# An audio tower layer on one core: token products two batches ahead in the later slots, VectorE's part behind the next maximum, routing in single operations

**Profiler page.** How to read it: one execution, slowest core, us unless ns; L and a number is a source line. 1 busy time by engine, 2 the same in 40 slices (tenths; PEclk the granted TensorE clock), 3 DMA queues, 4 the chain that set the end, 5 groups by cost and what they waited for, 6 DMA issues and landing times.

```text
span 1679.3 us, 33288 instructions
## 1 busy us (share of the span) xinstructions
PE 1505.8 (90%) x10648; PEld 1177.2 (70%) x10648; DVE 1060.4 (63%) x3397; ACT 747.0 (44%) x1560; POOL 831.7 (50%) x928
## 2 busy tenths in 40 slices
PE   6698998997998988989988878899999999999997
PEld 5475575564664754755745426889999999999997
DVE  2466777686677687677776732755565555555553
ACT  1126645554565455456455541433333333333332
POOL 5315436646446457457364351355645444444444
PEclk9679999998998999999999878999999999999999
DMA  3613636636536456457266872555564554564560
GB/s 112 159 50 111 146 105 167 158 102 167 135 112 166 126 145 161 125 150 165 80 171 163 243 214 93 172 167 188 190 211 169 175 199 168 171 211 155 168 207 30
DMA packets 167548, 256.24 MB, mean 153 GB/s; under 512 B 31060, under 2 KB 98574, under 8 KB 167376
## 3 DMA queue, kind: packets, MB, share of 16 engines
q1 hardware_dynamic: 108816, 166.66, 34.4%
q10 hardware_dynamic: 34944, 50.34, 10.0%
q0 software_dynamic: 23616, 37.12, 7.8%
HBM read 173.92 MB, written 75.29 MB: 148 GB/s over the span
## 4 chain that ended last, share of the span: by engine, by line
PE 61%; issue 12%; DVE 12%; DMA 5%; ACT 4%; SPq 3%; POOL 3%; ACTq 0%; DVEq 0%; POOLq 0%
PE yb L1540 14%; PE l1b L1524 14%; PE pab L1360 9%; PE pvb L1472 7%; PE mxb L1428 6%; PE stb L1447 5%; DVE unused L1065 4%; DMA qst<-negp 2%; PE pab L1408 1%; SPq L599 1%; PE rb L1489 1%; ACT parts L941 1%; ACT hf L974 1%; POOL xs L708 1%; ACT prob L867 1%
## 5 line engine op out<-in xcount | busy, mean ns | idle before, releaser
L867 ACT ACTIVATE prob<-stb 124x496 f32<-124x496 f32 (+2 forms) x832 | 398.9, 505 | 368.9 <-PE stb L1447 351.0
L1065 DVE CUSTOM_DVE_ANT_0 unused<-mxb,mask_row 124x372 bf16<-124x372 f32 (+4 forms) x768 | 350.9, 484 | 79.4 <-PE mxb L1428 76.5
L1428 PE MATMUL mxb<-kst,qst 96*124 96x372 bf16 (+4 forms) x1024 | 312.2, 337 | 80.2 <-DVE mxp L1065 56.7
L1540 PE MATMUL yb<-w2p,hp 128*128 x2448 | 333.7, 281 | 12.1 <-DVE yo L1315 12.1
L1524 PE MATMUL l1b<-x2T,w1s 128*128 128x384 f32 x1632 | 338.8, 343 | 1.2 <-DVE x2T L1269 1.2
L1447 PE MATMUL stb<-qst,kst 99*124 99x372 bf16 (+4 forms) x1024 | 306.9, 333 | 32.8 <-ACT prob L867 18.5
L1540 PEld LDWEIGHTS yb<-w2p,hp 128*128 128x128 f32 x2448 | 319.3, 189 | 22.7 <-issue 22.6
L974 ACT ACTIVATE hf<-l1b,b1c 128x384 f32<-128x384 f32 x272 | 158.1, 581 | 344.6 <-PE l1b L1524 337.8
L1524 PEld LDWEIGHTS l1b<-x2T,w1s 128*128 128x128 f32 x1632 | 276.6, 190 | 1.5 <-DVE x2T L1269 1.4
L1428 PEld LDWEIGHTS mxb<-kst,qst 96*124 96x124 bf16 x1024 | 136.8, 142 | 168.0 <-DVE mxp L1065 105.2
L1301 DVE CAST hp<-hf 128x384 fp32r<-128x384 f32 x272 | 106.2, 391 | 230.5 <-ACT hf L974 225.1
(11 more groups left out here) (182 smaller groups left out, 1492.7 us busy)
## 6 DMA issues: line engine op xcount, KB each, us to landing
w1s<-ws SPq DMA_DIRECT2D x34, 2048.0 KB, 8.8
qk_s<-parts SPq DMA_DIRECT2D x64, 279.0 KB, 3.6
xg<-xs SPq DMA_DIRECT2D x34, 396.0 KB, 8.2
kst<-qk_s SPq DMA_DIRECT2D x32, 279.0 KB, 3.8
qst<-qk_s SPq DMA_DIRECT2D x32, 279.0 KB, 5.3
wraw<-in_w_all ACTq DMA_DIRECT2D x32, 256.0 KB, 4.1
ws<-whi ACTq DMA_DIRECT2D x32, 256.0 KB
ws<-wlo ACTq DMA_DIRECT2D x32, 256.0 KB
```

The lines of the kernel that those rows point to most:

```text
L867: act.activation(dst, src, ACT.Exp, scale=DH ** -0.5).then_inc(exp_done, 1)
L1065: done = dve.tensor_tensor_reduce(out=unused[:, n % 2, e * w:(e + 1) * w], in0=src, in1=mask_row[:, T - w:T], scale=1.0, scalar=-3.0e38, o ...
L1428: done = nc.tensor.matmul(out, qst[g % NG][0:ROWS, h + e, TT * i:TT * i + TT], kst[g % NG][0:ROWS, h + e, k0:k0 + w], start=True, stop=True)
L1540: done = nc.tensor.matmul(yb[i][:, 0:D], hp[x][:, n % HPB, 128 * i:128 * i + 128], w2p[w][:, bass.ds(owners[t], 1), m, :], start=(m == 0 a ...
```

**Timings so far.**

| what | value |
|---|---|
| time, median of 3 | 1684.94 us (1684.1 to 1689.43) |
| the profiled execution's time | 1681.01 us |
| its span | 1679.3 us |
| TensorE matmul busy | 1505.8 us, 90% |
| VectorE busy | 1060.4 us, 63% |
| ScalarE busy | 747.0 us, 44% |
| GpSimd busy | 831.7 us, 50% |
| first and last start of a product of scores | 95.3 and 1012.1 us |
| mean granted clock | 0.948 |

**Computes.**

```python
x: (8, 750, 256) fp32
# token layer: context (-3, 0, 3), t_out = 744
h = concat([x[:, o:o + 744, :] for o in (0, 3, 6)], -1) @ W.T + b
# causal attention, 16 heads of 16, exact softmax
h = h + attn(layernorm(h))
# routed feed-forward: 4 experts, top 2, hidden 1024, exact gelu
f = layernorm(h).reshape(-1, 256)
vals, idx = top_k(f @ wr + br, 2);  gates = softmax(vals)
y = gelu(f @ w1[e] + b1[e]) @ w2[e] + b2[e]
h = h + sum_k gates_k * (y[idx_k] - c[idx_k] + c_sum)   # c[e] = gelu(b1[e]) @ w2[e] + b2[e]
```

**Patch.** The token products of batch 1 move into the front, between the queries and keys of batch 0 and its maxima; body b now makes those of batch b+2, each in three thirds of 6 matmuls in successive slots from slots 59, 66, 73, 83, 86 and 92 on, with its bank held open between them. Bodies 6 and 7 make none. The norm, transposes, queries and keys of the next batch move to slots 1 to 50, and the stack loads follow. On VectorE, the parts of "tok", "turn", "qk" and "proj" are held back until behind the next maximum. Routing ("gate", "place") runs one operation a slot rather than a few at a time.

```diff
-GATE_STEPS, PLACE_STEPS = 15, 11
+GATE_STEPS, PLACE_STEPS, PLACE_PIECES = 15, 11, 8
...
+TOK_PARTS = 3
+TOK_SLOT = (59, 66, 73, 83, 86, 92)
...
@@ -89,7 +91,8 @@
 def front_events():
 
     for i in range(NT):
-        yield "tok", i
+        for part in range(TOK_PARTS):
+            yield "tok", (0, i, part)
     yield "x_load", 1
     yield "norm", 0
     for i in range(NT):
@@ -99,12 +102,23 @@
     for p in range(3):
         yield "bias", p
     yield "h1_store", 0
+    yield "x_top_early", 1
+    yield "x_split_early", 1
     for n in range(8):
         yield "qk", n
-        if n in (5, 7):
-            yield "load_stack", n - 5
-            yield "load_stack", n - 4
-    yield from mx_events(0, NMX + LEAD)
+        if n in (3, 5):
+            yield "load_stack", n // 2 - 1
+        if n >= 4:
+            for part in range(TOK_PARTS):
+                yield "tok", (1, n - 4, part)
+    yield "x_load", 2
+    yield "load_stack", 2
+    yield "load_stack", 3
+    yield from mx_events(0, NMX)
+    for i in (4, 5):
+        for part in range(TOK_PARTS):
+            yield "tok", (1, i, part)
+    yield from mx_events(NMX, NMX + LEAD)
 
 
 def pv_events(g):
@@ -114,7 +128,7 @@
     yield NST * (g + 1) + PV_LAG + 1, ("pv_copy", g)
 
 
-def body_events(first, last):
+def body_events(first, ahead, last):
 
 
     beside = {}
@@ -128,10 +142,11 @@
                 put(s, *event)
     for i in range(NT):
         put(5 + i, "v", i)
-        if not last:
-            put(11 + 2 * i, "tok", i)
         if not first:
-            put(23 + 2 * i, "proj", i)
+            put(27 + 2 * i, "proj", i)
+        if ahead:
+            for part in range(TOK_PARTS):
+                put(TOK_SLOT[i] + part, "tok", (1, i, part))
     if not first:
         put(6, "fold", -1)
         put(10, "recip", -1)
@@ -141,17 +156,17 @@
         put(20, "scale", -1)
         put(4, "late_stack", 2)
         put(19, "late_stack", NG - 1)
-        put(36, "norm2", 0)
-        for i, s in enumerate((39, 40, 42, 43, 45, 46)):
+        put(39, "norm2", 0)
+        for i, s in enumerate((41, 42, 44, 45, 47, 48)):
             put(s, "scale2", i)
-        put(42, "h2_store", 0)
-        for p, s in enumerate((48, 49, 51, 52)):
-            put(s, "gate", p)
-        put(54, "count", 0)
-        put(55, "place", 0)
-        put(56, "place", 1)
-        for i, s in enumerate((58, 61, 64, 67, 71, 74, 78, 81, 84, 88, 91, 95)):
-            put(57 + 2 * i if last else s, "scatter", i)
+        put(44, "h2_store", 0)
+        for p in range(GATE_STEPS):
+            put(50 + p, "gate", p)
+        put(64, "count", 0)
+        for p, s in enumerate((67, 68, 69, 70, 71, 72, 73, 74)):
+            put(s, "place", p)
+        for i, s in enumerate((75, 77, 79, 82, 85, 87, 89, 92, 94, 97, 99, 102)):
+            put(75 + 2 * i if last else s, "scatter", i)
     for g, s in ((0, 45), (1, 60), (2, 86)):
         put(s, "fold", g)
     put(73, "recip", 0)
@@ -168,32 +183,32 @@
     if last:
         put(64, "res_load", 0)
     if not last:
-        for p in range(2 * KC):
-            put(2 + 2 * p, "x", p)
-        put(22, "norm", 0)
+        if ahead:
+            for p in range(2 * KC):
+                put(36 + 4 * p, "x", p)
+            put(53, "x_load", 2)
+        put(1, "norm", 0)
         for i in range(NT):
-            put(24 + 2 * i, "xn", i)
-        for n, s in enumerate((30, 32, 35, 36)):
+            put(11 + i, "xn", i)
+        for n, s in enumerate((14, 15, 17, 18)):
             put(s, "turn", n)
-        for p, s in enumerate((35, 36, 37)):
+        for p, s in enumerate((17, 18, 19)):
             put(s, "bias", p)
-        put(53, "h1_store", 0)
-        for n in range(4):
-            put(38 + 3 * n, "qk", n)
-            put(59 + 3 * n, "qk", n + 4)
-        put(51, "load_stack", 0)
-        put(72, "load_stack", 1)
-        put(35, "x_load", 1)
+        put(35, "h1_store", 0)
+        for n, s in enumerate((21, 25, 29, 33, 38, 42, 46, 50)):
+            put(s, "qk", n)
+        put(41, "load_stack", 0)
+        put(62, "load_stack", 1)
     else:
         for s, kind in ((68, "mx_row"), (70, "mx_turn"), (72, "mx_neg")):
             put(s, kind, NG - 1)
         for m, s in enumerate(W2_SLOT):
             put(s, "w2_load", m)
         put(30, "early_consts", 0)
-        put(58, "early_table", 0)
+        put(77, "early_table", 0)
         put(50, "small_load", 0)
-        put(74, "early_load", 0)
-        put(86, "early_load", 1)
+        put(80, "early_load", 0)
+        put(98, "early_load", 1)
     mx_at = NMX + LEAD
     mx_end = NG * NMX if last else NG * NMX + NMX + LEAD
     for s in range(NG * NST):
@@ -226,17 +241,41 @@
             held = []
 
 
+def behind_max(events):
+
+
+    held = []
+    for e in events:
+        if e[0] in ("tok", "turn", "qk", "proj"):
+            held.append(e)
+            continue
+        yield e
+        if e[0] == "mx":
+            yield from held
+            held = []
+    yield from held
+
+
 HOLDERS = ("tok", "turn", "qk", "v", "proj", "count", "mx_turn")
 
 
 def bank_table():
 
     table, used = {}, [0]
+
+    open_bank = [None]
 
     def emit(events, b, a):
         for kind, n in events:
-            if kind in HOLDERS:
+            if kind == "tok" and n[2]:
+                table[kind, b, a, n] = open_bank[0]
+                if n[2] == TOK_PARTS - 1:
+                    open_bank[0] = None
+            elif kind in HOLDERS:
                 table[kind, b, a, n] = used[0] % PAB
+                assert open_bank[0] != used[0] % PAB
+                if kind == "tok":
+                    open_bank[0] = used[0] % PAB
                 used[0] += 1
 
     over_batches(None, emit)
@@ -247,12 +286,12 @@
     return table
 
 
-def over_batches(eng, emit):
+def over_batches(eng, emit, order=iter):
 
 
     emit(front_events(), 0, 0)
     for b in range(NB):
-        emit(bank_in_turn(body_events(b == 0, b == NB - 1)), b, b + 1)
+        emit(order(bank_in_turn(body_events(b == 0, b + 2 < NB, b == NB - 1))), b, b + 1)
 
 
 TILE, TB = 384, 3
...
@@ -670,15 +709,16 @@
                 for kind, n in events:
                     if kind == "x":
                         c, step = divmod(n, 2)
+                        t = a + 1 if a else 0
                         if n == 0:
-                            pool.wait_ge(x_loaded, (a + 1) * (16 * KC))
-                            if a:
-
-                                pool.wait_ge(tok_full, a * NT)
+                            pool.wait_ge(x_loaded, (t + 1) * (16 * KC))
+                            if t:
+
+                                pool.wait_ge(tok_full, t * NT)
                         if step == 0:
                             pool.tensor_copy(xp[0][:, c, :], xraw[:, c, :]).then_inc(x_top, 1)
                         else:
-                            pool.wait_ge(x_top, a * KC + c + 1)
+                            pool.wait_ge(x_top, t * KC + c + 1)
                             pool.tensor_tensor(xp[1][:, c, :], xraw[:, c, :], xp[0][:, c, :].bitcast(fp32),
                                                ALU.subtract).then_inc(x_split, 1)
                     if kind == "norm":
@@ -870,6 +910,11 @@
                             act.wait_ge(x_split, (a + n) * KC)
                         for c in range(KC):
                             act.dma_start(xraw[:, c, :], xT[a + n, 128 * c:128 * c + 128, :]).then_inc(x_loaded, 16)
+                    if kind == "x_top_early":
+                        act.wait_ge(x_loaded, (n + 1) * (16 * KC))
+                        act.wait_ge(tok_full, n * NT)
+                        for c in range(KC):
+                            act.activation(xp[0][:, c, :], xraw[:, c, :], ACT.Copy).then_inc(x_top, 1)
                     if kind == "xn":
                         if n == 0:
                             act.wait_ge(rstd_ready, 2 * (a + 1))
@@ -1023,18 +1068,24 @@
                     held, at = {"place": ("count", 0), "mx_neg": ("mx_turn", n)}.get(kind, (kind, n))
                     if held in HOLDERS:
                         pab = pabs[bank_at[held, b, a, at]]
-                    if kind == "tok":
-                        dve.wait_ge(tok_full, a * NT + n + 1)
-                        if n == 0 and later(a):
-                            dve.wait_ge(h1_stored, a * ROW_INC)
-                        dve.tensor_tensor(h1[:, n, :], pab[0:TT, 0:DA], tokb_row[:, :], ALU.add).then_inc(tok_evac, 1)
-                        dve.wait_ge(tok_evac, a * NT + n + 1)
-                        dve.bn_stats(stats[:, n, :], h1[:, n, 0:D]).then_inc(bn_done, 1)
-                        if n == NT - 1:
-                            dve.wait_ge(bn_done, a * NT + NT)
+                    if kind == "x_split_early":
+                        for c in range(KC):
+                            dve.wait_ge(x_top, n * KC + c + 1)
+                            dve.tensor_tensor(xp[1][:, c, :], xraw[:, c, :], xp[0][:, c, :].bitcast(fp32),
```

(61 more changed lines are left out.)

**Forecast.** TensorE was taken to set the attention half's pace, unevenly; -14 us (six bodies), -3 us (VectorE's order), -9 us (body 6) and +11 us (front), experts' stage unchanged, summed to -15 us: 1670 us, range 1652 to 1685 us.

**After the run.** Run time went up by 0.58%.

| | before | after |
|---|---|---|
| time, median of 5 | 1687.99 us | 1697.19 us |
| ratio | | 1.0058, 95% interval 1.0037 to 1.0079 |
| span of the profiled execution | 1679.3 us | 1693.9 us |
| first product of scores (the front ends) | 95.3 us | 103.3 us |
| bodies 0 to 6 | 806.9 us | 810.9 us |

The change made the kernel slower. A body is the attention stage of one batch, 104 slots.

What follows compares the result with a forecast made beforehand.

Steps and rivals of the forecast that it cites:

- The holes of the later quarters are filled: Attention bodies, later quarters: token products laid there in thirds fill half of 7.7 us of holes and low clock, 3.8 us a body.
- The first quarter gives back 1.5 us: Each body's first quarter, losing its token products, comes nearer to VectorE's 19.6 us and gives back 1.5 us.
- the six bodies that were to win 14 us: Attention half: filled holes less the first quarter's loss gain 2.3 us in each of six bodies, -14 us.
- VectorE's part behind the next maximum, -3 us: Attention half: VectorE taking its part behind the next maximum shortens TensorE's waits for maxima somewhat, -3 us.
- Body 6 loses its products, -9 us: Body 6 no longer makes token products, but VectorE keeps it from shrinking by all of them: -9 us.
- The front, +11 us: Before the bodies: one more batch of products, +14.56 us, less some 4 us falling into the hole before the first maxima.
- The rival named beforehand: Thirds hold a shared bank open, VectorE bounds the first quarter, only the longer front remains: 1696 us; slower given 0.13.

**Why the prediction was wrong.**

The kernel was forecast to fall by 15 us, from 1684.9 to 1670 us; it rose by 9.2 us, from 1688.0 to 1697.2 us (ratio 1.0058, 1.0037 to 1.0079), outside the range of 1652 to 1685 us and on the other side.

**The main cause.** The bodies (the attention stage of one batch each) did not give back what the longer front costs. The token products had been the cover under which VectorE could stand for 3.8 us a body at the reciprocal of the sums of the exponentials, waiting for sums that a DMA brings. With the products gone from there, VectorE stood as long (26.6 us in all against 26.8), but TensorE now stood with it: 2.7 us a body instead of 0.6 in bodies 1 to 6, and by that hole its clock fell in five of the six to the lower level (1.2 GHz), where it had stayed at 1.00 in all six. Two runs show the price. With the reciprocal three slots later, its store right behind it and nothing else moved, the kernel took 1678.2 us, 19 us less than the changed kernel and less than the kernel before (ratio 0.995, 0.9926 to 0.9974). With 18 needless matmuls a body put in front of the hole, it took 1685.3 us, 12 us less by the medians and 8 us by the ratios, although TensorE had more to do. A third run moved the reciprocal and the chain behind it by five slots: the hole went too, but the chain came late, the projections waited 25.6 us for it, and the kernel took 1710.0 us, so it tells nothing of the hole's price.

**The holes of the later quarters are filled: half right.** Half of the 7.7 us of idle time read in the later part of a body, 3.8 us, was counted as filled. The idle time of the last two quarters, 6.2 us in the mean of bodies 1 to 5, fell by 2.1 us to 4.1. In the fourth body (body 3) the clock of the third quarter rose from 0.88 to 1.00. The direction held, the size was about half.

**The first quarter gives back 1.5 us: the step that failed.** It gave back 4.6 us (idle time 1.4 us before, 6.0 after, bodies 1 to 5), and the clock besides. Of the 4.6 us, 2.2 are the hole at the reciprocal, 1.3 are at the body's first slot, where the scores wait for the loaded maxima, and the rest lies in slots 17 to 24, mostly at the transposes of the next batch, which the change moved there and the forecast left out. The 1.5 us were a guess from VectorE's busy time of 19.6 us in a stretch of 30.7 us, which also ended four slots short of the quarter. A busy sum does not tell of an engine that stands at the head of its queue. The wait was in the trace of before, 3.82 us of VectorE in body 3, but it hardly stopped TensorE there, and so did not stand out among TensorE's waits. Only in body 7, which makes no token products, did it show before the change: TensorE stood for 2.70 us, and its clock was 0.83 over slots 10 to 25. With this, the six bodies that were to win 14 us (bodies 0 to 5) lost 6.5 us (691.6 to 698.1 us).

**VectorE's part behind the next maximum, -3 us: not shown.** With this part alone undone the kernel took 1699.9 us (ratio 1.0081, 1.0053 to 1.011), which can't be told from the changed kernel.

**Body 6 loses its products, -9 us: too large.** It went from 115.4 to 112.8 us. TensorE's busy time fell by 5.7 us there, not by the 14.56 us of a batch at full clock, while the clock went from 0.97 to 0.91; and idle time rose by 3.1 us. Most of the time freed on TensorE came back as low clock.

**The front, +11 us: right in kind, near in size.** It grew by 8.0 us. What it is made of was seen differently: four of the six new products did not delay the first maxima, and the loss is a hole of 3.8 us behind the first maxima, with VectorE waiting for ScalarE and ScalarE for a store, and 5.6 us of two products ahead of the first turn; a part of that is won back by a clock that is higher there (0.67 against 0.50 from the first maxima to the first scores). With two thirds of these products left out, the front became only 2.8 us shorter.

**The rival named beforehand** had the first quarter bound by VectorE and 1696 us. The time agrees within 1.2 us, which is luck, and the quarter is the right one, but not the reason: it is no amount of VectorE's work, since with the reciprocal moved by three slots VectorE does the same work in a stretch that is 16 us shorter over six bodies. Nor did the thirds cost anything that is seen: TensorE's busy time per body is 103.6 us after and 104.3 us before (bodies 1 to 5).

**What was not forecast at all** is the routing. With its operations put four to a slot the changed kernel took 1731.4 us, 34 us more, so in the changed kernel one operation a slot is worth much. The kernel before grouped them in other slots, with a hole of 2.1 us a body at slot 51 that is gone after; how much one operation a slot would bring there by itself was not tried.

**What stays open:** how much of the 9.2 us is the front's. The two traces say 8.0 us, but the run that shortened the front by 2.8 us did not become faster, since the clock in its bodies was lower (0.93 against 0.95) in that execution. Nor was the reciprocal moved in the kernel before, so it isn't known what moving the token products is worth once neither kernel stands at it. And the kernel with the reciprocal at slot 13 still took 8 us more than the 1670 us forecast.

**To carry to other kernels.**

Before work is moved off a full stretch, look there for waits of the other engines that don't stop the bounding engine yet: each wait that the work now covers can become a hole once it is gone, and the row of the waiting engine, not the bounding one's, has its length. Move such a wait (here three slots were worth 19 us) together with the work, and look at what hangs behind it, since five slots cost 13 us. Price a hole on TensorE by its length and by the busy time that grows behind it.

**What was not expected of the hardware.**

The clock fell around short holes in a TensorE that was mostly busy (712 of 811 us over bodies 0 to 6): with a hole of 2.6 to 3.1 us in each of bodies 1 to 6, windows of 21 to 24 us had a granted clock of 0.71 to 0.92 in five cases and 1.00 in one, with the same work in all. The fall is not the same from body to body, and times follow it: the ten executions with the last product moved earlier ran from 1690.0 us at a mean clock of 0.950 to 1715.0 us at 0.935. The Trainium skill's page "TensorE: Matmul & The Clock Gate", section "HAM oscillation — how this bites in real kernels", tells of a kernel in which waits between bursts of matmuls brought the clock down again and again; the traces here agree in kind, as the clock fell in five bodies of six that had such a pause.

And useless work can pay: with 18 extra matmuls a body TensorE's busy time over slots 10 to 25 stayed at 107.8 us (108.3 without them), and four of the six windows were at full clock, against one without them.
